# A transformer layer on one core: a new order of transfers in SyncE's queue

### Which function is being tuned?

```python
def reference(x, Wq, Wk, Wv, Wu, bu, W_r, W_k, W_v, mu_r, mu_k):
    # attention
    h = layernorm(x)
    q, k, v = rope(h @ Wq.T), rope(h @ Wk.T), h @ Wv.T       # 16 heads of 16 channels
    att = softmax(q @ k.transpose / sqrt(16))                # 512 x 512 for every head
    x = x + (att @ v) @ Wu.T + bu
    # channel mix
    h = layernorm(x)
    prev = h moved down by one token, zeros first
    xr = mu_r * h + (1 - mu_r) * prev
    xk = mu_k * h + (1 - mu_k) * prev
    return x + sigmoid(xr @ W_r.T) * (square(relu(xk @ W_k.T)) @ W_v.T)
```

### What was edited?

In SyncE's stream of one step, the loads of x and of the residual no longer stand between the first go of the stack loads and the maxima of group 2: x comes behind the second go of the stack loads, and the residual behind the first attention rows. In the steps before the loop, the stack loads also wait for the seven fills of constants by GpSimd.

```diff
@@ load_stacks(go)
                     if not s.active():
                         return
+                    if b.i is None and b.add <= 0:
+                        sp.wait_ge(const_ok, 7)
                     if go == 0:
                         sp.wait_ge(parts_out, s.count(32, 32))
                         carry_wait(b)
@@ step
                 store_out()
                 store_parts(b.plus(1), 1 - par, 1)
                 load_stacks(0)
-                load_x()
-                load_residual()
                 move_max(b, 2)
                 load_stacks(1)
+                load_x()
                 move_attn(b, 0)
+                load_residual()
                 move_max(b, 3)
                 move_attn(b, 1)
                 move_max(b.plus(1), 0)
```

### What did one profiled run look like?

The page is one execution under the profiler, slowest core; times in us unless marked ns, Lnnn a source line. Parts: engine busy times, 40 slices in busy tenths (PEclk is TensorE's granted clock), DMA queues, the critical chain, the costliest instruction groups (busy, mean ns, idle before and its releaser), DMA issues.

```text
span 2745.0 us, 47864 instructions
## 1 busy us (share of the span) xinstructions
PE 2331.0 (85%) x13084; PEld 1225.9 (45%) x13084; DVE 2020.2 (74%) x3982; ACT 1648.1 (60%) x3073; POOL 1390.9 (51%) x1184
## 2 busy tenths in 40 slices
PE   4889888889888898888889888898888889888895
PEld 3344444444444444444445444444444444444443
DVE  4677777787777787777777777787777778777772
ACT  2466666566666566665666666566666666666553
POOL 4335654455654455654455654455654455655224
PEclk7689998999989899999999899899998999999887
DMA  5432344432344432344432344432344432344400
GB/s 136 95 91 64 78 92 106 109 98 65 78 91 107 110 95 62 84 91 107 109 100 67 74 92 107 110 95 66 80 92 107 109 100 70 71 91 99 99 25 22
DMA packets 123319, 243.07 MB, mean 89 GB/s; under 512 B 20752, under 2 KB 75664, under 8 KB 116880
## 3 DMA queue, kind: packets, MB, share of 16 engines
q1 hardware_dynamic: 123024, 239.55, 37.9%
HBM read 136.71 MB, written 83.89 MB: 80 GB/s over the span
## 4 chain that ended last, share of the span: by engine, by line
PE 51%; DMA 20%; DVE 10%; issue 9%; SPq 7%; ACT 2%; DVEq 1%; POOL 0%; ACTq 0%; POOLq 0%
PE d_ps L954 21%; DMA k_st<-parts_scratch 15%; PE st_ps L894 13%; PE pv_ps L924 9%; PE s_ps L910 7%; DMA q_st<-mparts 5%; SPq L325 5%; DVE mx L692 4%; SPq L301 1%; DVE xrT L791 1%; ACT parts L584 1%; ACT probs L651 1%; DVE ynT L718 1%; PE d_ps L940 1%; DVE y L740 1%
## 5 line engine op out<-in xcount | busy, mean ns | idle before, releaser
L692 DVE TENSOR_REDUCE mx<-s_ps 128x1 f32<-128x512 f32 x2048 | 1340.5, 679 | 633.8 <-PE s_ps L910 628.5
L651 ACT ACTIVATE probs<-st_ps 128x512 f32<-128x512 f32 x2048 | 1155.1, 596 | 983.9 <-PE st_ps L894 973.6
L894 PE MATMUL st_ps<-q_st,k_st 50*128 50x512 f32 x2048 | 844.5, 479 | 272.3 <-DMA q_st<-mparts 225.9
L910 PE MATMUL s_ps<-k_st,q_st 48*128 48x512 f32 x2048 | 880.7, 499 | 90.5 <-DVE mx L692 48.9
L894 PEld LDWEIGHTS st_ps<-q_st,k_st 50*128 50x128 f32 x2048 | 345.3, 198 | 794.4 <-ACT probs L651 320.9
L924 PE MATMUL pv_ps<-probs,v_ext 128*32 128x512 f32 x4096 | 572.0, 632 | 0.0
L910 PEld LDWEIGHTS s_ps<-k_st,q_st 48*128 48x128 f32 x2048 | 356.9, 198 | 177.9 <-DVE mx L692 111.3
L472 POOL TENSOR_TENSOR rs<-ve,mhalf 128x2 f32<-128x2 f32 x128 | 89.6, 700 | 437.1 <-DVE mean L760 437.1
L464 POOL TENSOR_TENSOR f_lo<-yn,f_hi 128x512 fp32r<-128x512 f32 x128 | 164.0, 1292 | 222.0 <-ACT f_hi L619 222.0
L457 POOL TENSOR_TENSOR f_lo<-attnT,f_hi 128x512 fp32r<-128x512 f32 x64 | 87.0, 1359 | 198.9 <-ACT f_hi L607 198.9
L434 POOL TENSOR_TENSOR parts<-parts 128x1024 fp32r<-128x1024 f32 x62 | 147.4, 2378 | 65.1 <-ACT parts L584 65.1
(11 more groups left out here) (118 smaller groups left out, 4024.0 us busy)
## 6 DMA issues: line engine op xcount, KB each, us to landing
parts_scratch<-parts SPq DMA_DIRECT2D x64, 1024.0 KB, 5.1
q_st<-parts_scratch SPq DMA_DIRECT2D x64, 512.0 KB, 7.3
k_st<-parts_scratch SPq DMA_DIRECT2D x64, 512.0 KB, 9.2
xn<-in_L_attn_x_dram SPq DMA_DIRECT2D x32, 512.0 KB, 11.6
q_st<-parts_scratch SPq DMA_DIRECT2D x64, 256.0 KB, 12.6
k_st<-parts_scratch SPq DMA_DIRECT2D x64, 256.0 KB, 14.1
y<-in_L_attn_x_dram SPq DMA_DIRECT2D x32, 512.0 KB, 14.6
attnT<-attn SPq DMA_DIRECT2D x512, 32.0 KB, 2.0
```

Of the source, the lines that this page charges most:

```text
L651: nc.scalar.activation(probs[:, u % SLOTS, j, :], st_ps[:, n % 2, :], ACT.Exp, scale=float(D) ** -0.5).then_inc(exp_done, 1)
L692: nc.vector.tensor_reduce(mx[:, col:col + 1], s_ps[:, n % 2, :], AX.X, ALU.max).then_inc(max_done, 1)
L894: nc.tensor.matmul(st_ps[:, n % 2, :], k_st[par][row:row + SROWS + MROWS, slot, c * P:(c + 1) * P], q_st[par][row:row + SROWS + MROWS, slo ...
L910: nc.tensor.matmul(s_ps[:, n % 2, :], q_st[at][row:row + SROWS, slot, qc * P:(qc + 1) * P], k_st[at][row:row + SROWS, slot, :], start=True ...
```

### How fast was the old version?

| what | value |
|---|---|
| time, median of 3 | 2743.91 us (2730.71 to 2745.52) |
| the profiled execution's own time | 2746.84 us |
| its span | 2745.0 us |
| TensorE busy, mean granted clock | 2331.0 us (85%), 0.898 |
| VectorE busy | 2020.2 us (74%) |
| ScalarE busy | 1648.1 us (60%) |
| GpSimd busy | 1390.9 us (51%) |
| chain that ended last: TensorE, DMA, VectorE | 51%, 20%, 10% |
| of that chain: stack loads, maxima's transfers | 15%, 5% |

### Faster or slower?

Run time went down by 2.7%.

The changed kernel takes 2664.82 us (median of 4 runs, 2652.25 to 2672.08) against 2739.67 us before in the same comparison: a ratio of 0.9725, 95% interval 0.9675 to 0.9774. That is 74.85 us less, or 2.4 us for each of some 31 steps.

A forecast was written before the change was run, and what follows sets the result against it. Bound by transfers: the first new maximum's reduction 3.5 us earlier plus up to 2 us from the clock, taken as 4.2 us in each of some 31 steps, 130 us, giving 2615 us, range 2565 to 2680.

The forecast's parts named there:

- the bound: Where the change acts, the kernel was taken to be bound by transfers and not by an engine.
- the rival: x and residual share engines with attention rows; x lands near 1451, VectorE waits 1.5 us longer, about 2790 us; slower: 0.05.
- the sum: 3.5 to 5.5 us in each of some 31 steps, taken as 4.2 us, 130 us in all.
- main term: In SyncE's queue, 1 MB taken from ahead of the maxima and the second stack go, about 7.4 us.
- removes nearly all of the 5.05 us: TensorE's idle time for the maxima of group 2, 5.05 us, nearly vanishes as they land near 1436 us.
- a higher clock: TensorE, with one pause less, keeps the higher clock for more of unit 9: up to another 2 us.
- x is now last: x lands 3.7 us after the stacks, near 1445.5 us, and VectorE meets it just ahead of the first new maximum.

### Why was the prediction right in direction and range, and too high in the gain?

**Main cause.** The gain comes from taking x and the residual, 1 MB, from ahead of the maxima of group 2 and of the second stack loads in SyncE's queue. TensorE's waits for maxima fell from 225.9 to 111.1 us, and the second go landed 10.4 us after its issue instead of 14.1. With the second go put ahead of the maxima those waits rose to 352.6 us and the kernel to 2810.49 us. SyncE's own waits ahead of the two loads do not explain this: in both kernels it issued the maxima within 0.03 us of VectorE's finishing them, in each of the 30 steps read, and only their landing moved. So the bytes ahead in the queue set when these small transfers land. The Trainium skill, "DMA: Bandwidth & Descriptors", section "Queues, rings and completion order", says that each DMA engine takes a ring's descriptors in order, though completions of different transfers may overtake each other. By that rule, what stands ahead counts, and these runs agree: 111.1 us of waits behind the first go alone, 352.6 us with the second go ahead too.

**Right: the bound and the direction.** The forecast of 2615 us (2565 to 2680) held the measured 2664.82 us in its range. The stage was bound by transfers, and the rival, x and residual sharing the engines until x lands too late, did not happen: with the residual issued later still the kernel took 2669.3 us, and x landed 13.5 us after its issue against 13.6. The gain is 2.4 us for each of 31 steps, where 4.2 were forecast. That the time still lies in the range, near its slow end, is owed to the width of the range and not to the sum, whose main term was twice too large.

**The term that was mis-sized: what 1 MB ahead is worth.** The prediction took the 3.7 us between the landings of x and of the residual as the time that each costs in the queue, so 7.4 us for both. Measured, both together are worth 3.7 us, half of that: the second go came 3.7 us sooner after its issue, and the product behind the maxima 3.65 us sooner in the median step. Each load moved alone brought the second go 1.5 us (14.1 to 12.6). The stacks and x were forecast to land 17.9 and 21.4 us after the first stack load's issue; by the issues of the step read and the median landings they came at 20.8 and 24.8 us. The first new row maximum, forecast 3.5 us earlier, came 0.56 us earlier in the step read and 2.0 us in the median step.

**The step that failed: "removes nearly all of the 5.05 us".** The maxima were to land about when they are asked for. In the step read the idle time in front of them went only from 5.05 to 3.68 us. That step was a mild one: the median went from 6.97 to 3.4 us, and the waits of the whole execution from 225.9 to 111.1 us, 3.7 us for each of 31 steps. About half of the wait stayed. With the second go behind the maxima cut to an eighth, 79.3 of these 111.1 us remained. That they come from the first go's 2 MB ahead is inferred; no run took that load away.

**The clock did not come back.** The prediction hoped for up to 2 us in each step from a higher clock, and named no row from which it was worked out. Instead the same 13084 matmuls kept TensorE busy for 2352.9 us against 2331.0 us before, 403.5 us of it at the lower level of its clock against 378.3. Its idle time fell by 107.3 us (414.0 to 306.7), so 21.9 us of that were lost again. The mean granted clock did rise, from 0.898 to 0.910, but what fell was the idle time at the lower level (181.1 to 73.8 us). In the step read it worked at 0.51 after the idle time of 3.68 us, as it did at 0.50 after 5.05 us before, and unit 8 took 6.6 us. With the second go cut to an eighth the kernel took 2533.26 us; its span was 125.8 us below that of the change, 70.5 us of it in TensorE's busy time for the same matmuls, with 281.6 us at the lower level where the change had 403.5, and 55.3 us in its idle time.

**Right: x is now last.** x was forecast to land 3.7 us after the stacks; by the median landings it does so by 4.0 us (issue at 11.23 and landing 13.6 us later, against 10.44 and 10.4, counted from the first stack load). VectorE's waits for x rose by 118.5 us, against 201.2 us that it waits less for TensorE. TensorE does the key products meanwhile: in the step read its next score product came 2.07 us earlier though the first new row maximum came only 0.56 us earlier. x's size adds little: with seven eighths of x left out the kernel took 2655.6 us, 13.7 us less than a kernel with the whole load on the same chip. But VectorE still waited 104.8 of 136.6 us for what was left of it, so what this wait itself costs was not measured.

**The sum.** VectorE's two waits, for score products and for x, move with the span in every run. VectorE is busy for 2015 to 2022 us in all of them, so its idle time has to follow the span: the table shows which waits changed, and not why. All rows are against the one profiled execution before.

| kernel | both waits against before | span against before |
|---|---|---|
| the change | -82.7 us | -85.4 us |
| residual alone moved | -22.4 us | -24.5 us |
| x alone moved | -8.1 us | -9.2 us |
| residual later still | -80.5 us | -83.1 us |
| x cut to an eighth | -96.2 us | -95.6 us |
| second go cut to an eighth | -215.3 us | -211.2 us |
| second go ahead of the maxima | +53.1 us | +54.8 us |

**What stays open.** The two moves give far more together (2.75%) than one by one (0.9% each). For x alone the reason is seen: VectorE's waits for it (134.4 us) eat what the earlier maxima give, and TensorE's busy time rose by 31.1 us (2331.0 to 2362.1) while its idle time fell by 40.3. Moving the residual alone leaves no such wait, yet gives 24.5 us of the span; there the second half megabyte ahead is worth more than the first (waits for maxima 225.9, 182.1, 111.1 us; landing 14.1, 12.6, 10.4 us), and why was not tried. With x moved first the waits fall in nearly equal parts (225.9, 170.1, 111.1 us). The wait for constants that the change adds ahead of the loop stood in all runs; TensorE's first score product came at 62.6 us against 63.7 us before, so little can hang on it.

### What carries over to other kernels?

In one issuing engine's queue, put the transfers in the order in which the engines will need them, and count the bytes ahead of a small transfer that an engine waits for: 16 KB of row maxima waited behind megabytes here. The gap between two landings is not what a transfer costs in the queue; estimate both ways, from the landing of one in a quiet queue too (3.4 us here for 512 KB, against 14.6 us in a full one). Read a wait in several steps before counting it for all: here one step showed 5.05 us and the median was 6.97. A load moved to the end brings its own wait in a fixed instruction order, and an earlier arrival that still leaves a long pause need not win back TensorE's clock.

### What did the runs show that was not expected?

- Position counted more than size: in the step read, 64 KB of x behind the second go were waited for until 0.15 us after the second go had freed TensorE.
- The kind of the bytes ahead counts: 1 MB of stacks ahead of the maxima gave 352.6 us of waits, 1 MB of x and residual 225.9 us.
- The length of one pause did not settle the granted clock behind it. With the second go cut to an eighth it stayed at 1.00 behind an idle time of 2.16 us, and was 0.51 over the 10 us behind one of 2.13 us in another step; in the change it was 0.51 behind 3.68 us, and 0.74 over the 10 us behind 3.45 us; before the change, 0.50 behind 5.05 us. In these traces every record of the clock is at 0.50 or 1.00, and a value between is the mean of a stretch with both. The Trainium skill, "TensorE: Matmul & The Clock Gate", "Part 1: The HAM clock gate", says that the gate passes either half of the pulses or all of them; these records agree.
